# Second layer's attention over chosen rows: taken batch by batch, with a softmax by banks of four heads

## The diff under test

Batch 0's fetched rows are turned and projected between the score matmuls of batch 1, and its logits are formed before batch 1's rows are fetched. The softmax goes by banks of four heads: VectorE takes the bank's maximum and multiplies it by minus the scale; ScalarE takes the exponential straight from PSUM, one head an instruction, with that value as bias and the head's sum by `accum_out`; VectorE takes the reciprocal and scales. The subtraction and the summing instruction are gone. The turned weights are copied to SBUF by VectorE (those of batch 1's last bank by ScalarE). Batch 0 is multiplied by Wc while batch 1 is still in its softmax, and the residual is added in two halves.

```diff
@@ cross1_pe
-            for b in range(B):
-                pe.wait_ge(mem_arrived[b], 16)
...
-            pe.wait_ge(memT_ready, 2)
...
+            pe.wait_ge(ctx_back[0], KB * 16)
+            pick_part(0, range(16)).then_inc(pick_scores, 1)
+            pe.wait_ge(ctx_back[1], KB * 16)
+            pick_part(1, range(0, 10))
+            turn_mem(0)
+            pick_part(1, range(10, 12))
+            project_mem(0)
+            pick_part(1, range(12, 16)).then_inc(pick_scores, 1)
+            logits(0)
+            turn_mem(1)
+            project_mem(1)
+            logits(1)
+            for j in range(C):
+                turn_la(0, j)
+            for j in range(C):
+                last = mix_mem(0, j, psum[:, PICK_BANK[0], j * P:(j + 1) * P])
+            last.then_inc(x1o_filled, 1)
+            turn_la(1, 0)
+            need(pe, BLK_X1 + 1)
+            pe.wait_ge(x1o_ready, 1)
             for c in range(C):
+                last = out_x1(0, c)
+            last.then_inc(x1_proj, 1)
+            for j in range(1, C):
+                turn_la(1, j)
+                mix_mem(1, j - 1, psum[:, PICK_BANK[1] + j - 1, 0:P]).then_inc(x1o_filled, 1)
+            mix_mem(1, C - 1, psum[:, PICK_BANK[1] + C - 1, 0:P]).then_inc(x1o_filled, 1)
+            for c in range(C):
+                pe.wait_ge(x1o_ready, c + 2)
+                last = out_x1(1, c)
             last.then_inc(blk_used, 1)
@@ cross1_act
-                nc.scalar.activation(la[:, b, :, :], la[:, b, :, :], ACT.Exp, scale=float(1.0 / np.sqrt(DK).astype(np.float32))).then_inc(la_exp, 1)
-            for n in range(B * C):
-                act.wait_ge(laT_filled, n + 1)
-                nc.scalar.copy(laT[:, n // C, 4 * (n % C):4 * (n % C) + 4, :], bank4(n)).then_inc(laT_ready, 1)
...
+            def exp_la(b, j):
+                act.wait_ge(lm_ready, C * b + j + 1)
+                for i in range(4):
+                    h = 4 * j + i
+                    ins = nc.scalar.activation(la[:, b, h, :], psum[:, PICK_BANK[b] + j, i * P:(i + 1) * P], ACT.Exp,
+                                               bias=nlm[:, b, h:h + 1], scale=LA_SCALE, accum_out=ls[:, b, h:h + 1])
+                ins.then_inc(la_exp, 1)
+            copy_mem(0)
+            copy_mv(0)
+            exp_la(0, 0)
+            exp_la(0, 1)
+            copy_mem(1)
+            exp_la(0, 2)
+            copy_mv(1)
+            exp_la(0, 3)
+            for j in range(C):
+                exp_la(1, j)
@@ cross1_dve
-                link(dve, nc.vector.reduce_max(lm[:, b, :], logits, AX.X))
-                nc.vector.tensor_tensor(la[:, b, :, :], logits, per_elem(lm[:, b, :], P), ALU.subtract).then_inc(la_shift, 1)
...
-                link(dve, nc.vector.reduce_sum(ls[:, b, :], la[:, b, :, :], AX.X))
...
+            def largest_la(b, j):
+                dve.wait_ge(la_filled, C * b + j + 1)
+                heads = slice(4 * j, 4 * j + 4)
+                link(dve, nc.vector.reduce_max(lm[:, b, heads], bank4(PICK_BANK[b] + j), AX.X))
+                nc.vector.tensor_scalar(nlm[:, b, heads], lm[:, b, heads], -LA_SCALE, None, ALU.mult).then_inc(lm_ready, 1)
+            def scale_la(b, j):
+                dve.wait_ge(la_exp, C * b + j + 1)
+                heads = slice(4 * j, 4 * j + 4)
+                link(dve, nc.vector.reciprocal(ls[:, b, heads], ls[:, b, heads]))
+                nc.vector.tensor_tensor(la[:, b, heads, :], la[:, b, heads, :], per_elem(ls[:, b, heads], P), ALU.mult).then_inc(la_ready, 1)
+            def copy_laT(b, j):
+                dve.wait_ge(laT_filled, C * b + j + 1)
+                nc.vector.tensor_copy(laT[:, b, 4 * j:4 * j + 4, :], bank4(PICK_BANK[b] + j)).then_inc(laT_ready, 1)
+            pick_dve(0)
+            spread_mk(0)
+            pick_dve(1)
+            for j in range(C):
+                largest_la(0, j)
+            scale_la(0, 0)
+            spread_mk(1)
+            scale_la(0, 1)
+            largest_la(1, 0)
+            largest_la(1, 1)
+            scale_la(0, 2)
+            largest_la(1, 2)
+            largest_la(1, 3)
+            scale_la(0, 3)
+            for j in range(C):
+                copy_laT(0, j)
+            scale_la(1, 0)
+            dve.wait_ge(x1o_filled, 1)
+            nc.vector.tensor_copy(x1oT[:, :, 0:P], bank4(PICK_BANK[0])).then_inc(x1o_ready, 1)
+            copy_laT(1, 0)
+            for j in range(1, C):
+                scale_la(1, j)
+                if j < C - 1:
+                    copy_laT(1, j)
+            dve.wait_ge(x1_proj, 2)
+            nc.vector.tensor_tensor(x_res[:, 0, :], x_res[:, 0, :], psum[:, X1_BANK[0], :], ALU.add)
             dve.wait_ge(blk_used, BLK_X1 + 2)
-            link(dve, nc.vector.tensor_tensor(x_res[:, :, :], x_res[:, :, :], psum[:, 2:4, :], ALU.add))
+            link(dve, nc.vector.tensor_tensor(x_res[:, 1, :], x_res[:, 1, :], psum[:, X1_BANK[1], :], ALU.add))
```

More of the change, by code:

```diff
@@ L1772, in build @@
         lm = sb("lm", [P, B, H])
+        nlm = sb("nlm", [P, B, H])
         ls = sb("ls", [P, B, H])
         ctx_back = [sem(f"ctx_back{b}") for b in range(B)]
-        qp_filled = sem("qp_filled")
+        x1_proj = sem("x1_proj")
         qp_ready = sem("qp_ready")
@@ L1784, in build @@
         memT_ready = sem("memT_ready")
-        mk_filled = sem("mk_filled")
+        mkv_filled = sem("mkv_filled")
         mkz_ready = sem("mkz_ready")
-        mv_filled = sem("mv_filled")
         mv_ready = sem("mv_ready")
         la_filled = sem("la_filled")
-        la_shift = sem("la_shift")
+        lm_ready = sem("lm_ready")
         la_exp = sem("la_exp")
@@ L1796, in build @@
         x1o_ready = sem("x1o_ready")
+        PICK_BANK = (4, 0)
+        MEM_BANK, MK_BANK, MV_BANK = (4, 0), (6, 1), (7, 2)
+        X1_BANK = (5, 6)
+        LA_SCALE = float(1.0 / np.sqrt(DK).astype(np.float32))
         def cross1_pe(pe):
@@ L1806, in cross1_pe @@
                 if ec % 2:
-                    last.then_inc(qp_filled if ec == 1 else blk_used, 1)
+                    last.then_inc(x1_proj if ec == 1 else blk_used, 1)
             pe.wait_ge(qp_ready, 2)
-            for b in range(B):
[L1810 to L1815, removed]
@@ L1816, in cross1_pe, with pick_part, turn_mem @@
-            pe.wait_ge(at_found, 1)
-            for b in range(B):
+            def pick_part(b, parts):
+                for n in parts:
+                    kb, c = n // C, n % C
+                    last = nc.tensor.matmul(psum[:, PICK_BANK[b] + kb, :], qpT[:, c, b * P:(b + 1) * P],
+                                            ctxT_sb[b][kb][:, c, :], start=c == 0, stop=c == C - 1)
+                return last
+            def turn_mem(b):
                 pe.wait_ge(mem_arrived[b], 16)
                 for c in range(C):
-                    last = nc.tensor.transpose(psum[:, 4 + b, c * P:(c + 1) * P], mem[:, b, c * P:(c + 1) * P], C_("ident"))
+                    last = nc.tensor.transpose(psum[:, MEM_BANK[b], c * P:(c + 1) * P], mem[:, b, c * P:(c + 1) * P], C_("ident"))
@@ L1821, in cross1_pe @@
                 last.then_inc(memT_filled, 1)
-            pe.wait_ge(memT_ready, 2)
-            for c in range(C):
[L1824 to L1858, removed]
+            def project_mem(b):
+                pe.wait_ge(memT_ready, b + 1)
+                for c in range(C):
+                    last = nc.tensor.matmul(psum[:, MK_BANK[b], 0:P], S_("x1_k")[:, c, :], memT[:, c, b * P:(b + 1) * P],
+                                            start=c == 0, stop=c == C - 1)
+                last.then_inc(mkv_filled, 1)
+                for c in range(C):
+                    last = nc.tensor.matmul(psum[:, MV_BANK[b], 0:DK], memT[:, c, b * P:(b + 1) * P], S_("x1_v")[:, c, :],
+                                            start=c == 0, stop=c == C - 1)
+                last.then_inc(mkv_filled, 1)
@@ new lines, in logits, with turn_la @@
+            def logits(b):
+                pe.wait_ge(mkz_ready, b + 1)
+                pe.wait_ge(mv_ready, b + 1)
+                for j in range(C):
+                    nc.tensor.matmul(psum[:, PICK_BANK[b] + j, :], qpT[:, j, b * P:(b + 1) * P], mkz[:, b, :, :],
+                                     start=True, stop=True).then_inc(la_filled, 1)
+            def turn_la(b, j):
+                pe.wait_ge(la_ready, C * b + j + 1)
+                for i in range(4):
+                    last = nc.tensor.transpose(psum[:, PICK_BANK[b] + j, i * P:(i + 1) * P], la[:, b, 4 * j + i, :], C_("ident"))
+                last.then_inc(laT_filled, 1)
@@ new lines, in mix_mem, with out_x1 @@
+            def mix_mem(b, j, out):
+                pe.wait_ge(laT_ready, C * b + j + 1)
+                for i in range(4):
+                    last = nc.tensor.matmul(out[DK * i:DK * i + DK, :], mvt[:, b, :], laT[:, b, 4 * j + i, :], start=True, stop=True)
+                return last
+            def out_x1(b, c):
```

(61 more changed lines are left out.)

## The program it belongs to

```python
qp = einsum('bld,ed->ble', q, Wq)
scores = einsum('bld,bmd->blm', qp, kv)
idx = argmax(scores, axis=-1)
mem = take_along_axis(kv, idx[..., None], axis=1)   # one context row per query row
mk, mv = split(einsum('ble,fe->blf', mem, Wkv), 2)  # 32 columns each, shared by the heads
logits = einsum('bhld,bmd->bhlm', qh, mk) / sqrt(32)
out = einsum('bhlm,bmd->bhld', softmax(logits), mv)
return einsum('bld,ed->ble', out, Wc)               # added to x
```

## The kernel as it stood

| what | value |
|---|---|
| time, median of 3 runs | 1422.09 us (1420.35 to 1425.65) |
| profiled execution's own time | 1425.5 us |
| its span | 1423.6 us |
| PE busy | 1308.6 us (92%) |
| DVE busy | 903.0 us (63%) |
| ACT busy | 681.0 us (48%) |
| this stage, first score matmul to end of the residual's addition | 1028.17 to 1108.22 us |
| mean granted TensorE clock | 0.949 of full speed |

### One profiled run, no edit

One profiled execution on the slowest core, in us unless ns is written; L12 is line 12 of the kernel. 1 busy time (PEld: TensorE's weight loads), 2 busy tenths in 40 slices (PEclk: granted clock), 3 DMA queues, 4 the chain that ended last, 5 costly groups with the idle time before them and its releaser, 6 DMA issues.

```text
span 1423.6 us, 23104 instructions
## 1 busy us (share of the span) xinstructions
PE 1308.6 (92%) x9674; PEld 1116.3 (78%) x9674; DVE 903.0 (63%) x1131; ACT 681.0 (48%) x755; POOL 12.0 (1%) x18
## 2 busy tenths in 40 slices
PE   7999999999999996986699999999776869999998
PEld 6898999889999983755477777777534649999997
DVE  4566565666665557586678888888325567544443
ACT  4444444544444342742377777777203134555442
POOL 0000000000000000000000000000100000000000
PEclk9999999999999997786799999999987989999999
DMA  7111011301010031010089999999910224445552
GB/s 279 35 31 35 27 35 49 122 20 34 20 34 20 20 119 60 31 59 33 29 328 342 338 347 340 342 339 366 333 41 0 93 84 179 177 177 179 184 188 84
DMA packets 50218, 197.63 MB, mean 139 GB/s; under 512 B 12113, under 2 KB 20561, under 8 KB 30417
## 3 DMA queue, kind: packets, MB, share of 16 engines
q1 hardware_dynamic: 47792, 187.41, 36.4%
q0 software_dynamic: 2336, 8.91, 1.8%
HBM read 195.78 MB, written 0.52 MB: 138 GB/s over the span
## 4 chain that ended last, share of the span: by engine, by line
PE 84%; DVE 10%; issue 2%; ACT 2%; DMA 1%; SPq 0%; POOL 0%; POOLq 0%; DVEq 0%; ACTq 0%
PE psum L442 13%; PE psum L2108 13%; PE psum L417 12%; PE psum L1524 8%; PE psum L469 4%; PE psum L1544 4%; PE psum L494 4%; PE psum L1527 4%; PE psum L2090 3%; PE psum L1547 2%; PE psum L2121 2%; PE psum L1940 1%; PE psum L453 1%; PE psum L1556 1%; PE psum L966 1%
## 5 line engine op out<-in xcount | busy, mean ns | idle before, releaser
L1585 DVE TENSOR_TENSOR arena_r<-ring,arena_r 128x2048 fp32r<-128x2048 f32 x96 | 219.6, 2289 | 37.0 <-ACT arena_r L1579 36.7
L442 PE MATMUL psum<-ring_r,arena_r 128*128 128x256 f32 x1536 | 201.1, 289 | 3.5 <-ACT arena_r L710 2.5
L442 PEld LDWEIGHTS psum<-ring_r,arena_r 128*128 128x128 f32 x1536 | 191.7, 194 | 4.2 <-issue 2.7
L417 PE MATMUL psum<-arena_r 128*128 128x512 f32 x768 | 186.0, 397 | 9.2 <-ACT arena_r L744 9.1
L1579 ACT CAST arena_r<-ring 128x2048 fp32r<-128x2048 f32 x96 | 183.4, 1913 | 17.0 <-PE psum L1527 11.1
L2108 PE MATMUL psum<-arena_r 128*128 128x256 f32 x1536 | 184.5, 283 | 1.1 <-DVE arena_r L2167 1.1
L2108 PEld LDWEIGHTS psum<-arena_r 128*128 128x128 f32 x1536 | 184.4, 192 | 1.2 <-issue 1.2
L417 PEld LDWEIGHTS psum<-arena_r 128*128 128x128 f32 x768 | 143.1, 190 | 41.5 <-issue 8.0
L2063 DVE TENSOR_TENSOR arena_r<-ring,arena_r 128x2048 fp32r<-128x2048 f32 x44 | 100.8, 2292 | 117.0 <-ACT arena_r L2058 117.0
L2058 ACT CAST arena_r<-ring 128x2048 fp32r<-128x2048 f32 x44 | 83.7, 1901 | 111.2 <-PE psum L2108 85.3
L1524 PE MATMUL psum<-arena_r 128*128 128x512 f32 x512 | 132.5, 401 | 1.3 <-issue 1.3
(11 more groups left out here) (307 smaller groups left out, 1652.7 us busy)
## 6 DMA issues: line engine op xcount, KB each, us to landing
ring<-in_stream SPq DMA_DIRECT2D x151, 1024.0 KB, 4.9
arena<-in_ctxT POOLq DMA_DIRECT2D x8, 1024.0 KB, 12.0
arena<-in_ctxT SPq DMA_DIRECT2D x7, 1024.0 KB, 8.3
arena<-in_wk SPq DMA_DIRECT2D x16, 256.0 KB, 3.1
wv_in<-in_wv SPq DMA_DIRECT2D x8, 512.0 KB, 3.3
arena<-in_wq SPq DMA_DIRECT2D x16, 256.0 KB, 2.6
arena<-in_wk SPq DMA_DIRECT2D x16, 128.0 KB, 3.1
arena<-in_wo SPq DMA_DIRECT2D x2, 1024.0 KB, 6.1
```

Source lines behind the costliest of these rows:

```text
L417: last = nc.tensor.matmul(bank, wk_sb[wp][:, c, w], cx[xp][kb][:, c, :], start=c == wp == xp == 0, stop=c == C - 1 and xp == 1)
L442: last = nc.tensor.matmul(bank[:, q * T:(q + 1) * T], cx[xp][kc // 4][:, c, kc % 4 * P:(kc % 4 + 1) * P], wv_sb[wp][:, c, :], start=c == w ...
L1585: nc.vector.tensor_tensor(mwlo[p % MB], ring[(BLK_MOE + p) % RING][:, :], mwhi[p % MB].bitcast(fp32), ALU.subtract).then_inc(moe_lo if p < ...
```

## A guess before measuring

TensorE bounds the whole span, but in this stage waits for fetched rows, then VectorE. Steps added in sequence ended the addition at 1099.2 instead of 1108.2 us, 9 us saved: 1413.5 us, range 1409 to 1418.5.

## On the chip

The edit saved 0.59% of the run time.

The changed kernel took 1415.58 us (median of 6 runs, 1411.15 to 1416.47) beside 1422.87 us for the kernel before (median of 6, 1420.35 to 1425.65): a ratio of 0.9941, with a 95% interval of 0.9922 to 0.9959. The forecast was 1413.5 us against 1422.09, a ratio of 0.994.

What follows compares the result with a forecast made beforehand.

Steps and rivals of the forecast that it cites:

- What bounds: From last score matmul to residual's addition, TensorE mostly waits, for fetched rows then VectorE; what this chain loses, the kernel loses.
- The size: Whole kernel: 9 us saved, 1413.5 us; faster by over 0.5% had chance 0.65, within 0.5% 0.31.
- The work of batch 0 put between batch 1's scores: Batch 0's turns and projections between batch 1's scores: 3.5 us, so batch 1's rows arrive at 1068.0 instead of 1064.5.
- From the turn of batch 1's rows to the end of their logits: Batch 1's turn, copy, projection, mask and four logits: about 9.3 us, to 1077.3, while batch 0's softmax runs.
- the low clock: After TensorE's wait, clock stays low, some 20 us of work takes up to twice as long: about 1430 us; slower 0.04.
- From the end of batch 1's logits to the end of the addition: Stage's last part, from 1077.3 to 1099.2, with VectorE as the queue, then batch 1's output matmuls 3.5 and half addition 0.6.
- the end of batch 0's output matmuls: VectorE's remaining batch 0 work ends near 1084; batch 0's four output matmuls, 3.5 us, end near 1088.
- the three rounds of turn, copy and scale for batch 1: After batch 0's output matmuls, three rounds for batch 1 at 2.2 us each, reaching 1095.
- ScalarE hides behind VectorE: In the softmax, ScalarE's 32 small exponentials with sums should hide behind VectorE, unless the sum costs much more than a short pass.
- the 9.1 us of removed passes: In the softmax, two subtractions and two sums of 2048 elements leave the chain: 9.1 us of VectorE.

## Afterwards

### Why the forecast time was right, and its credit was not

The main cause of the measured gain is that two things were done together: VectorE no longer makes two of its passes over the logits (subtraction and sum, 9.1 us), and the softmax goes by banks of four heads. With both, and the old order of the batches, the stage, from the first score matmul to the end of the residual's addition, fell from 80.05 to 70.49 us (the kernel to 0.9921 of before, 0.9895 to 0.9948). The passes removed alone gave a stage of 79.09 us (the kernel 0.9987, 0.9972 to 1.0003), the banks alone 81.07 (1.0011, 0.9994 to 1.0028). The staggering of the batches, the largest part of the diff, changed that by 0.1 us (70.40), and by nothing that the times show (0.9941, 0.9922 to 0.9959).

Point by point:

- What bounds. The forecast said that in this stage TensorE waits for VectorE and that nothing behind it can start sooner. Right: the stage shrank by 9.65 us, and what follows it took 315.4 us before and 315.3 after.
- The size. Forecast 9 us and 1413.5; the stage gave 9.65 us, and the timed kernels a ratio of 0.9941 (0.9922 to 0.9959), 8.4 us of 1422.87, and 7.3 by the difference of the medians. That the size came out so close is in part luck, as the next three points show.
- The work of batch 0 put between batch 1's scores was priced at 3.5 us. It delayed VectorE's choice of batch 1's rows by 2.4 (30.16 us behind the first score matmul against 27.77), and these rows were turned 1.2 us earlier than forecast (38.60 against 39.8). This term was mis-sized.
- From the turn of batch 1's rows to the end of their logits the forecast had 9.3 us. It took 12.0 (1062.26 to 1074.30 us): the four logits alone took 6.26 us, where batch 0's took 3.60 at the full clock. The forecast had named the low clock as the way to a slower kernel, and left it out of its sum. With four extra matmuls, whose results are overwritten, put into the wait for the fetched rows, the granted clock was 1.00 there and the stage 2.6 us shorter, in one profiled execution: that danger was real, at some 2.6 us and not the 16.5 between the forecast's 1413.5 and the 1430 that it gave for this case, for the clock was back at 1.00 from 1080 to 1090 us and the output matmuls took 3.67 and 3.70 us a batch.
- From the end of batch 1's logits to the end of the addition the forecast had 21.9 us, and it took 19.8. Up to the end of batch 0's output matmuls these were 9.4 us and not 10.7, and the three rounds of turn, copy and scale for batch 1 took 6.0 and not 7. So the sum, 71.0 us for a stage of 70.4, was held by three misses of 1.2, 2.7 and 2.1 us, the middle one against the other two.
- "ScalarE hides behind VectorE": right with banks. Within a burst the exponentials with their sums followed one another every 0.34 us, and in the changed kernel VectorE never waited for them; in the old order of the batches it waited once, 0.65 us. With the same exponentials on whole batches VectorE waited 5.3 us for them.
- The credit. The forecast named the 9.1 us of removed passes as what the chain loses and the inserted work as what it gains, and gave the banks no share. Its time does not come from that subtraction but from adding up the steps with all three parts in place, so the number stood; as an account of the saving it fails. The passes taken away without banks were worth 1.0 us and not 9. Put back into the changed kernel, with its banks and its order, they cost 9.05 us. Neither part saved anything clear of noise by itself; each removed the other's obstacle.

Why the two belong together is seen in lengths within the stage. Banks start the first maximum 2.5 us sooner, since one bank of logits suffices. But an instruction of 512 elements takes VectorE 0.61 to 0.72 us from start to start, a quarter of 2048 elements only 0.57, and with the passes left in a bank needs four of them and a reciprocal, 2.86 us: from the first maximum to the last scale that is 22.9 us in place of 18.8. With the passes gone it is 14.1. The passes removed without banks give 16.4, held up by ScalarE, whose 16 exponentials a batch (5.5 us) stand between whole maxima and whole scales. And a third share is TensorE's clock: where VectorE's chain is long, TensorE idles, and it then turns and mixes at the lower of its two levels, 1.2 and not 2.4 GHz. With banks and the passes left in, the clock was 0.50 from 1090 to 1100 us and the two mixes took 3.64 us; with them gone, the clock was 1.00 there (1080 to 1090 us) and they took 2.1.

The Trainium skill, "VectorE: DVE Perf Modes", section "The TRN2 errata — SBUF-src ops pay a fixed extra latency per instruction", says that VectorE's operations with their source in SBUF pay a fixed price for each instruction, so that many small tiles pay it many times. The traces agree: 0.69 us busy for 512 elements and 2.29, not four times 0.69, for 2048. The maxima, read from PSUM, show the same two lengths as the scales, read from SBUF.

Why staggering gave nothing: it gained the wait for the second fetch (batch 0's logits and maxima ran there) and paid 2.4 us at the scores and rounds of about 2.25 us for batch 1's last banks, in which VectorE and TensorE waited for each other. With the passes put back it is worth 1.6 us (81.07 to 79.45), with them gone 0.1. This account of the two sides is read from the traces; only the net was measured. With batch 0's turns and projections moved behind all the scores, the stage took 68.96 us: the price at the scores was gone, but the half clock then fell on batch 0's logits (6.44 us) and on the last output matmuls (5.28 us and not 3.70). Differences of 1 to 2 us between single profiled executions are of the size of one such fall of the clock, and the timed ratios do not separate these kernels.

### What to carry to other kernels

When a chain passes between two engines, cutting work into smaller pieces and cutting passes away may each be worth nothing and together a great deal: try both at once before dropping either. Count what a smaller piece costs per instruction on the engine that is the queue, and look whether the other engine becomes the queue. Compare the length of the stage and not the spans of two executions, and price an idle TensorE by the granted clock of the stretch behind the wait, not by its idle time alone.

### What the runs showed of the hardware

- Four short matmul groups show the clock's price: after a wait of 5 us for the fetch, TensorE's turn took 1.11 us, the two projections 2.08 and 1.75, the logits 6.26, at a granted clock of 0.50 that rose only within the logits (0.84 from 1070 to 1080 us); with four extra matmuls put into the wait the first three took 0.66, 1.16 and 0.98, and the logits 5.37. The Trainium skill, "TensorE: Matmul & The Clock Gate", section "What's actually happening", says that idling throttles the array to 1.2 GHz and activity releases it; the two lengths of the turn, 1.11 and 0.66 us, agree.
- The sum that comes with an exponential is an instruction of its own, a read of the accumulator of 0.19 to 0.24 us in the changed kernel, yet one pair follows the other every 0.34 us.
- ScalarE's durations in the trace grow during such a burst (0.36 to 0.55 us for one exponential of 128 elements, in the kernel with whole batches) while the starts stay 0.34 us apart. The starts, not the mean busy time, give its rate.
- The second fetch of 128 rows of 2 KB took 3.3 to 3.4 us from its start on GpSimd to TensorE's first use, in the kernels before and after alike.
